# Type part of the first relational layer as six rows and one pass of one-hot rows, in place of a spread embedding tile

## The edit

The feature tile 6 is no longer filled. In each relation and combine of the first convolution, the type embeddings (high and low, 6 columns, and the same 6 once more from column 32) are multiplied by the seventh weight tile in two matmuls. ScalarE copies the 38 rows to `types_rows` in rounded form, VectorE replaces rows 32 to 37 by what the rounding lost, and one matmul for each node tile (or each half of the nodes) multiplies them by one-hot rows `nth` of 38 partitions. The type tile stands fifth in the order of the weights; the one-hot pass stands last. The step `embed` keeps only a memset.

```diff
+def feature_order(i):
+    k = list(range(RGCN_IN[i]))
+    return k if i > 1 else k[:EMB_AT] + [6] + k[EMB_AT:6]
...
@@ TensorE
+            def types_product(s, n, w):
+                q = acquire("types", s, banks=1)
+                pe.wait_ge(*at("embed operands"))
+                pe.wait_ge(*at("weights lo", n))
+                for b in range(2):
+                    last = mm(slot(q)[:TYPE_ROWS, :w], emh[:, :], pair(n, b), start=b == 0, stop=b == 1)
+                last.then_inc(*up("weights_used", "weights used", n))
+                G.same(("weights used", n), "filled", "types", s)
...
+                        if k0 == typed_k:
+                            types_product(s, first_tile[s] + k0, w)
+                            k0 += 1
+                            continue
...
+                            if typed_k and block_k[-1] == len(src) - 1:
+                                pe.wait_ge(*at("types lo", s))
+                                for t in range(ns):
+                                    m = rows_in(s, s0 + t)
+                                    last = mm(slot(qs[g])[:m, t * pitch:t * pitch + w],
+                                              nth[:, P * (s0 + t):P * (s0 + t) + m],
+                                              types_rows[:, typed_order[s] % 2, :w], start=False, stop=True,
+                                              skip_group_check=True)
...
-                elif kind == "embed":
-                    q = acquire(*s)
-                    pe.wait_ge(*at("embed operands",))
-                    for c in range(2):
-                        for a in range(2):
-                            last = mm(halves(q, TD)[:, c, :], emh[:, a, :], nth[:, HC * c:HC * c + HC],
-                                      start=a == 0, stop=a == 1)
...
@@ TensorE, combine
+                        if i == 1 and k == EMB_AT:
+                            types_product(s, n, 128)
+                            continue
...
+                    if i == 1:
+                        pe.wait_ge(*at("types lo", s))
+                        for half in range(2):
+                            last = mm(halves(q, 128)[:, half, :], types_rows[:, typed_order[s] % 2, :128],
+                                      nth[:, HC * half:HC * half + HC], start=False, stop=True, skip_group_check=True)
...
@@ ScalarE
+            def types_hi(s, w):
+                i = typed_order[s]
+                act.wait_ge(*at("filled", "types", s))
+                if i >= 2:
+                    act.wait_ge(*at("types used", i - 2))
+                A(types_rows[:, i % 2, :w], slot(fill_of["types", s])[:TYPE_ROWS, :w], ACT.Copy).then_inc(
+                    *up("types_hi", "types hi", s))
...
+                elif s[:2] == ("relation", 1):
+                    types_hi(s, s[4])
                 elif kind == "combine":
+                    if s[1] == 1:
+                        types_hi(s, 128)
...
@@ VectorE
+            def types_low(s, w):
+                i = typed_order[s]
+                q = fill_of["types", s]
+                dve.wait_ge(*at("types hi", s))
+                low = types_rows[32:TYPE_ROWS, i % 2, :w]
+                minus_hi(low, slot(q)[32:TYPE_ROWS, :w], low).then_inc(*up("types_lo", "types lo", s))
+                G.same(("types lo", s), "free", q)
```

More of the change, by code:

```diff
@@ L52 @@
 CLONES = 2
+TYPE_ROWS = 38
+EMB_AT = 4
 LOW_BY_PE = (2, 3, 4)
@@ L425, in weight_tiles @@
             f0 = RGCN_CHUNKS[i][c][0]
-            tiles = [(I[f"rel_{i}"][r, 128 * k:128 * k + 128, f0:f0 + w], 128, w) for k in range(RGCN_IN[i])]
+            tiles = [(I[f"rel_{i}"][r, 128 * k:128 * k + 128, f0:f0 + w], 128, w) for k in feature_order(i)]
             begin(s, tiles)
@@ L431, in weight_tiles @@
             f0 = RGCN_CHUNKS[i][c][0] + 128 * f
-            out[s] = [(I[f"root_{i}"][128 * k:128 * k + 128, f0:f0 + 128], 128, 128) for k in range(RGCN_IN[i])]
+            out[s] = [(I[f"root_{i}"][128 * k:128 * k + 128, f0:f0 + 128], 128, 128) for k in feature_order(i)]
         if s[0] == "combine_rows":
@@ L507, in build @@
                  "bounds_step", "bounds", "count_rows", "edge_sums", "graph", "pool_const", "pool_step",
-                 "x_added", "embed", "embed_hi", "mean_step", "log_counts", "log_mask",
+                 "x_added", "embed", "types_hi", "types_lo", "mean_step", "log_counts", "log_mask",
                  "repeats", "repeat_step", "clones", "degree_rows", "stage_root", "stage_step"]
@@ L662, in build @@
         ownf = sa("ownf", [P, NT], F32, 4 * NT)
-        nti = sb("nti", [R, N], I32, oprob)
-        ntf = sb("ntf", [R, N], F32, oprob + 2528)
-        nth = sb("nth", [R, NP], F32R, oprob + 2 * 2528)
+        nti = sb("nti", [TYPE_ROWS, N], I32, oprob)
+        ntf = sb("ntf", [TYPE_ROWS, N], F32, oprob + 2528)
+        nth = XA[:TYPE_ROWS, 6, 0, :]
         nodesf = sb("nodesf", [128, NP], F32, oprob + 3 * 2528)
         typed = sb("typed", [128, 2, NP], BF16, oprob + 4 * 2528)
[L669 to L672, removed]
+        oe = -(-(oprob + 4 * 2528 + 4 * NP) // 32) * 32
+        types_rows = sb("types_rows", [TYPE_ROWS, 2, WMAX], F32R, oe)
+        oe += 8 * WMAX
+        emf = sb("emf", [TD, R], F32, oe)
+        emh = sb("emh", [TD, TYPE_ROWS], F32R, oe + 32)
+        rid = sb("rid", [TYPE_ROWS, 1], F32, oe + 192)
+        rii = sb("rii", [TYPE_ROWS, 1], I32, oe + 224)
+        beyond = sb("beyond", [TYPE_ROWS, 1], F32, oe + 256)
+        assert oe + 288 <= oprob + 3 * tile_b + 2048
         assert base + oa <= nc.sbuf_usable_end, (base + oa, nc.sbuf_usable_end)
@@ L710, in source @@
                 return [(XA, k, 128) if k < 9 else (XB, k - 9, 128) for k in range(16)]
-            return [((XB if s[1] == 2 else XA), k, 128) for k in range(RGCN_IN[s[1]])]
+            return [((XB if s[1] == 2 else XA), k, 128) for k in feature_order(s[1])]
         def source_ready(s, k):
@@ L719, in source_ready @@
             if s[1] == 1:
-                return ("embed lo",) if k == 6 else ("input lo", 2, NT - 1)
+                return ("input lo", 2, NT - 1)
             c = next(c for c, (f0, w) in enumerate(RGCN_CHUNKS[s[1] - 1]) if f0 <= 128 * k < f0 + w)
@@ L779, in build @@
         combine_list = list(combine_order)
+        typed_order = {s: i for i, s in enumerate(x for x in STEPS if x[:2] in (("relation", 1), ("combine", 1)))}
         def agg_key(l, h, f):
@@ L835, in _ @@
                     k_to = len(src) - BY_ROWS if by_rows else k_to
-                    for k0 in range(k_from, k_to or len(src), 2):
+                    typed_k = EMB_AT if s[:2] == ("relation", 1) else None
+                    k0 = k_from
+                    while k0 < (k_to or len(src)):
+                        if k0 == typed_k:
+                            types_product(s, first_tile[s] + k0, w)
+                            k0 += 1
+                            continue
                         block_k = range(k0, min(k0 + 2, k_to or len(src)))
+                        k0 += 2
                         for g in mine:
                             s0, ns, pitch = gs[g]
-                            if k0 == 0:
+                            if block_k[0] == 0:
                                 qs.append(acquire("rows", s, g, banks=-(-ns * pitch // BANK)))
@@ L865, in _ @@
                                                   start=k == 0 and i == 0 and t * pitch % BANK == 0,
-                                                  stop=k == len(src) - 1 and i == 2, skip_group_check=True)
-                                if g == len(gs) - 1 and k < block_k[-1]:
+                                                  stop=k == len(src) - 1 and i == 2 and typed_k is None,
+                                                  skip_group_check=True)
+                                if g == len(gs) - 1 and (k < block_k[-1] or typed_k and k == len(src) - 1):
                                     last.then_inc(*up("weights_used", "weights used", n))
+                            if typed_k and block_k[-1] == len(src) - 1:
[5 more added lines that the diff above has]
+                                              types_rows[:, typed_order[s] % 2, :w], start=False, stop=True,
+                                              skip_group_check=True)
                             if block_k[-1] == len(src) - 1:
                                 last.then_inc(*up("psum_filled", "filled", "rows", s, g))
-                        if block_k[-1] == len(src) - 1:
+                        if block_k[-1] == len(src) - 1 and typed_k:
+                            G.same(("filled", "rows", s, len(gs) - 1), "types used", typed_order[s])
+                        elif block_k[-1] == len(src) - 1:
                             G.same(("filled", "rows", s, len(gs) - 1), "weights used", n)
@@ L1030, in _ @@
                        skip_group_check=True).then_inc(*up("psum_filled", "filled", *s))
-                elif kind == "embed":
-                    q = acquire(*s)
```

(58 more changed lines are left out.)

## The computation

```python
h = jnp.concatenate([x, node_emb[node_type]], axis=-1)      # 625 x (768 + 128)
h = jax.nn.relu(rgcn_conv(h, src, dst, edge_type, w_rel1, w_root1, b1))

def rgcn_conv(h, src, dst, edge_type, w_rel, w_root, bias):
    xw = jnp.einsum('nd,rde->rne', h, w_rel)                 # three relations, 896 x 896
    msg = xw[edge_type, src]
    ...
    agg = jax.ops.segment_sum(msg, dst, num_segments=num_nodes)
    return agg + h @ w_root + bias
```

## Baseline

| what | before |
|---|---|
| median of 3 runs | 1705.56 us |
| lowest and highest | 1702.25, 1707.59 us |
| span of the profiled execution | 1704.0 us |
| busy: PE, DVE, ACT, POOL | 1519.9, 842.4, 598.1, 532.0 us |
| first convolution, by the chain of waits | about 792 to 1100 us |
| PE busy from 900 to 970 us | 69.37 of 70.00 us, granted clock 1.00 |
| PE busy from 970 to 1040 us | 69.37 of 70.00 us, granted clock 1.00 |

### Its profile

The page is one execution under the profiler, slowest core; times in us unless marked ns, Lnnn a source line. Parts: engine busy times, 40 slices in busy tenths (PEclk is TensorE's granted clock), DMA queues, the critical chain, the costliest instruction groups (busy, mean ns, idle before and its releaser), DMA issues.

```text
span 1704.0 us, 26873 instructions
## 1 busy us (share of the span) xinstructions
PE 1519.9 (89%) x10095; PEld 1467.4 (86%) x10095; DVE 842.4 (49%) x2151; ACT 598.1 (35%) x1191; POOL 532.0 (31%) x635
## 2 busy tenths in 40 slices
PE   4978999998889999887999999999999998857787
PEld 3758988997879999887999999999999998756787
DVE  7787776325477742364532313141321315489743
ACT  3334554223344542222323232212223121258721
POOL 2235324242233332232213243323234131234322
PEclk9989999998999999997999999999999999869898
DMA  2322111123211111232112122112133222101122
GB/s 93 87 80 60 43 37 46 51 78 95 69 50 50 50 38 51 65 114 87 36 29 64 46 64 64 52 52 64 35 93 86 78 72 92 46 22 35 35 74 92
DMA packets 88988, 105.49 MB, mean 62 GB/s; under 512 B 9689, under 2 KB 80840, under 8 KB 88861
## 3 DMA queue, kind: packets, MB, share of 16 engines
q1 hardware_dynamic: 72850, 75.06, 15.4%
q10 hardware_dynamic: 16011, 28.73, 5.2%
HBM read 88.12 MB, written 11.78 MB: 59 GB/s over the span
## 4 chain that ended last, share of the span: by engine, by line
PE 63%; DVE 14%; issue 7%; ACT 7%; DMA 5%; POOL 3%; DVEq 1%; ACTq 0%; POOLq 0%
PE ps L863 36%; PE ps L1067 7%; PE ps L959 5%; PE ps L1049 4%; DVE junk L1943 3%; PE ps L916 2%; PE ps L1111 2%; DVE prob L1994 2%; DMA xl<-x_scratch 2%; PE ps L1088 2%; DMA xl<-in_x 1%; POOL pairs L1203 1%; PE ps L886 1%; DMA x_first<-in_x 1%; DVE Hg L1623 1%
## 5 line engine op out<-in xcount | busy, mean ns | idle before, releaser
L1203 POOL TENSOR_TENSOR pairs<-stage,pairs 128x256 fp32r<-128x256 f32 (+2 forms) x466 | 368.3, 809 | 780.5 <-ACT pairs L1286 779.2
L863 PE MATMUL ps<-pairs,XB 128*125 128x256 f32 (+2 forms) x2760 | 402.3, 306 | 19.1 <-issue 10.4
L863 PEld LDWEIGHTS ps<-pairs,XB 128*125 128x125 f32 (+1 forms) x2760 | 391.4, 193 | 22.4 <-issue 12.4
L863 PE MATMUL ps<-pairs,XA 128*125 128x256 f32 (+3 forms) x2505 | 359.5, 304 | 8.4 <-DVE asp L1943 3.0
L863 PEld LDWEIGHTS ps<-pairs,XA 128*125 128x125 f32 (+1 forms) x2505 | 353.0, 189 | 11.0 <-DVE asp L1943 3.2
L1286 ACT ACTIVATE pairs<-stage 128x256 fp32r<-128x256 f32 (+2 forms) x466 | 185.4, 423 | 502.8 <-PE ps L863 377.1
L1623 DVE TENSOR_TENSOR Hl<-ps,Hl 125x768 fp32r<-125x768 f32 (+3 forms) x57 | 43.6, 818 | 270.6 <-ACT Hl L1338 270.6
L959 PE MATMUL ps<-AT,Hg 125*128 125x314 f32 (+1 forms) x1080 | 165.0, 312 | 3.6 <-DVE rl L2031 3.6
L959 PEld LDWEIGHTS ps<-AT,Hg 125*128 125x128 f32 (+1 forms) x1080 | 159.9, 189 | 4.5 <-DVE rl L2031 3.7
L1244 POOL TENSOR_SCALAR prob<-prob,rden 125x625 f32<-125x625 f32 x80 | 86.6, 1083 | 206.6 <-DVE rden L2010 206.6
L916 PE MATMUL ps<-ident,prob 125*125 125x125 f32 x475 | 84.3, 319 | 39.7 <-POOL prob L1244 20.6
(11 more groups left out here) (225 smaller groups left out, 1689.2 us busy)
## 6 DMA issues: line engine op xcount, KB each, us to landing
stage<-in_W SPq DMA_DIRECT2D x210, 128.0 KB, 2.3
stage<-in_rel SPq DMA_DIRECT2D x99, 192.0 KB, 2.4
stage<-in_root SPq DMA_DIRECT2D x91, 64.0 KB, 1.8
x_scratch<-xo ACTq DMA_DIRECT2D x15, 375.0 KB
xl<-x_scratch ACTq DMA_DIRECT2D x15, 375.0 KB
stage<-in_rel SPq DMA_DIRECT2D x42, 128.0 KB, 2.1
stage<-in_root SPq DMA_DIRECT2D x12, 192.0 KB, 2.4
stage<-in_W SPq DMA_DIRECT2D x12, 192.0 KB, 2.4
```

The costliest lines, as they stand in the source:

```text
L863: last = mm(o, X[:rows, xi, a, P * (s0 + t):P * (s0 + t) + m], pair(n, b), start=k == 0 and i == 0 and t * pitch % BANK == 0, stop=k == le ...
L1203: nc.gpsimd.tensor_tensor(pair(n, 1), staged(n), pair(n, 0).bitcast(F32), ALU.subtract).then_inc(*up("weights_lo", "weights lo", n))
```

## Forecast, written ahead of the run

The prediction took TensorE to bound the first convolution: 15 us saved on matmuls, against waits of 17 us in relations and 28 us in combines, gave +30 us, 1735 us, with 8 in 10 between 1720 and 1749.

## On the chip

Slower: a run takes 3.9% more time than it did.

The kernel became 3.9% slower: 1770.19 us (median of 4 runs) against 1703.9 us, a ratio of 1.0389 with a 95% interval from 1.0366 to 1.0412. The profiled execution after spans 1763.6 us, against 1704.0 us before.

A forecast was written before the change was run, and what follows sets the result against it.

The forecast's parts named there:

- Waits in the combines: In seven combines, the one-hot pass waits for ScalarE's copy, which stands behind splits for the next five tiles: 28 us.
- Waits in the relations: In nine relations, ScalarE's copy stands ahead of a weight split; TensorE idles 1.9 or about 2.3 us: some 17 us.
- Two waits as the whole of the loss: In the first convolution, two waits are added, since ScalarE works in order: 17 us in relations, 28 in combines.
- a wait was priced at its own length: In the first convolution, waits counted as idle time only: some 17 us in relations, 28 us in combines.
- The saving: First convolution: fewer matmuls save 10.7 us in relations, 3 in combines, 1 more without the spread tile: about 15 us.
- The sum: Whole kernel: -15 saved, +17 waits in relations, +28 waits in combines, together +30 us, giving 1735 us.
- The way to the other side: Splits before the combine's copy finish sooner, GpSimd's relation tiles are ready; some 5 us of waits against 15 saved: 1696 us.

## Afterwards

### Why the prediction was right in direction and too small

It said 1735 us, slower by 30 us, within 1720 to 1749; the kernel took 1770.19 us, slower by 66. The main cause of the outcome is where the new work stands in engines that work strictly in order. Three pieces of it were moved, with not an instruction of the arithmetic changed: ScalarE's copy of the type rows in the combines, the same copy in the relations, and VectorE's low half of the type rows. That took the kernel from 1770.19 to 1701.54 us. Misplaced, they made TensorE idle for 48.0 us more than before the change, and the idle time lowered its clock, which cost 22.9 us more. On the order within these engines the Trainium skill has a sentence ("TensorE: Matmul & The Clock Gate", section "Architectural detail: the array is 16× 32×32, not 1× 128×128"): ScalarE's and VectorE's queues are strict FIFO. The trace agrees: VectorE sat idle for 17.70 us at one wait while counts that needed nothing from it stood behind. The steps:

- **Waits in the combines, 28 us predicted: right in cause, a little large.** ScalarE's copy of the type rows stood behind its splits of later weights. TensorE waited 24.2 us for it: 1.8 to 1.9 us in the first combine of a chunk of columns (2.7 predicted), 4.6 in the middle one (4) and 4.3 to 5.4 in the last (5.4). With that copy alone moved forward the kernel took 1737.3 us, and the wait was 0.
- **Waits in the relations, 17 us predicted: right in cause, near in size.** The copy stood ahead of the splits of the last two weight tiles. The waits were 15.7 us in all, about 2.1 each in 384 columns (2.3 predicted) and 1.6 in 256 (1.9). With those splits alone moved ahead of the copy they were 0 and the kernel took 1753.23 us.
- **Two waits as the whole of the loss: this step failed. It left out VectorE, about 7 us of waiting.** The prediction followed the new instructions of ScalarE and asked what stood behind them, but not those of VectorE. There the low half of the type rows stood ahead of 12 us of column counts (15.6 us as they then ran), which the next step's transposes need. TensorE waited 10.4 us for the mean matrix, where it had waited 3.4 us for other work of VectorE. With the low half alone moved behind the counts the kernel took 1758.77 us.
- **It failed most in that a wait was priced at its own length, with nothing for the clock: 22.9 us.** The sum held no term for TensorE's clock, which had stood at 1.00 from 900 to 1040 us before the change. After it, behind waits of 4.6 and 7.3 us the granted clock was 0.50 (1.2 of 2.4 GHz) for some 4 us of work, and then 1.00 again; 60 matmuls that took 8.99 us elsewhere took 10.49 to 11.39 us behind the four long waits in the combines. In the first relation the clock was at 0.50 when the stretch began. With a wait of 2.15 us in that relation it stayed there until 806 us; before the change it was 1.00 from 797.3 to 804 us, and with the splits moved so that this wait was gone it was 1.00 from 800 to 804 us. These are single traces, and no run took this one wait out alone. The price is the busy time of the same 1604 matmuls, 258.4 us as changed and 235.5 us with the three pieces moved: 22.9 us, nearly half as much again as the 48 us of idle time that the change added. That the waits lower the clock is shown by the copy in the combines moved alone: without the waits, the 84.0 us of relation sums behind them went back to 75.4 us.
- **The saving, 15 us predicted: this term was mis-sized.** In the traces it is 241.8 - 235.5 = 6.3 us of busy time, and about half of that is clock again: weighted by the granted clock, the work is 235.9 us before and 232.9 us with the three pieces moved, some 3 us less (an estimate from windows of 1 us). What was dropped was sized well: 181 matmuls, about 28.5 us at the rates of the trace before (27 predicted). What was added was priced like ordinary matmuls, at 12 to 13 us for 91; with the three pieces moved they are busy for 21.9 us, 0.24 us each.
- **The sum.** Predicted -15 + 17 + 28 = +30. In the traces: -6.3 (busy time saved) + 48.0 (idle) + 22.9 (clock) = +64.6 us for the first convolution. The idle time comes near the 45 us predicted partly by luck: the two waits foreseen were 39.9 us and not 45, the mean matrix added 7.0, and the combines' waits for GpSimd's low halves, also not in the sum, 3.0 (5.5 against 2.5); other short waits shrank by 1.9. So the forecast fell short by the clock (22.9 us) and by the saving (8.7 us) and, on balance, by only 3.0 us of waiting.
- **The way to the other side**, on which the splits would be done sooner than in the old trace and the low halves ready, did not happen: 24.2 and 15.7 us were waited for.

The three moves made alone gave back 32.9, 17.0 and 11.4 us, 61.3 in all, and together 68.6. The 7.3 us between the two are not clear of the scatter, with intervals of 4 to 9 us to either side on each time, so whether they are worth more together is not shown.

### What to carry to other kernels

When new work is given to an engine that runs its list in order, ask two things for every engine that gets some, not for the first one only: what stands ahead of it that is later than it needs to be, and what stands behind it that was running ahead. TensorE waited 4.6 us for a copy of 0.25 us in one place, and 7.3 us for counts that stood behind a subtraction of 0.55 us in another.

On a stage that TensorE fills, price a wait of several microseconds at more than its length: here 48 us of idle time took another 22.9 us by the clock. A wait of 2 us is not safely free either: in the first relation, where the clock was low at the start, it stayed low for 9 us longer once there was such a wait in it.

A trade of many matmuls for fewer is to be priced with rows of matmuls of the new shape. The kernel before had such a row nearby, its four matmuls of the spread tile, with 3 rows of contraction and 314 columns, which took 0.34 us each from start to start (1.41 us for the four). It has to be read with its clock, 0.50. At that clock the relation sums, 125 rows and the same 314 columns, took 0.26 us each.

### What the runs showed of the hardware that was not expected

**A matmul with 38 rows of contraction cost more than one with 128.** The timeline of the kernel with all three moves, in a relation of 384 columns:

```profile
824.01 2.26 PE L894 MATMUL ps<-pairs,XA 128*125 128x384 f32 x12
...
826.19 0.29 PEld L905 LDWEIGHTS ps<-types_rows,XA 38*125 38x125 f32 x2 [0.25 <-issue]
826.20 0.61 PE L905 MATMUL ps<-types_rows,XA 38*125 38x384 f32 x2
...
826.74 2.04 PEld L894 LDWEIGHTS ps<-pairs,XA 128*125 128x125 f32 x12 [0.26 <-issue]
826.74 2.36 PE L894 MATMUL ps<-pairs,XA 128*125 128x384 f32 x12
```

From start to start the twelve matmuls of 128 rows take 2.19 us, 0.18 each, and the two of 38 rows 0.54 us, 0.27 each. The weight load stands still for 0.25 us on going to 38 rows, and for 0.26 us on coming back. What is lost seems to go by the change and not by the matmul: four such matmuls in a row in 256 columns took 0.66 us in the changed kernel, where four of 128 rows take 0.47 (315 of them stood 0.118 us apart in the kernel before). That is 0.19 us more for the group, and for the group of two above it is 0.18 us. That fewer rows save nothing is what the Trainium skill says of the weight load ("TensorE: Matmul & The Clock Gate", section "LDWEIGHTS (loading the stationary operand)"): its time goes by the columns of the weights and not by the contraction. The trace agrees: a load of 38 rows and 125 columns took 182 ns, one of 128 rows 187. Why the load stops at the change was not tried.

**VectorE's counts took twice as long beside GpSimd's splits.** One piece took 0.80 to 0.81 us alone, and 1.62 us at 831.16 in the kernel after, while GpSimd worked on these three tiles:

```profile
829.90 3.75 POOL L1249 TENSOR_TENSOR pairs<-stage,pairs 128x384 fp32r<-128x384 f32 x3 [19.67 <-ACT pairs L1332]
```

In the kernel before, the pieces that ran beside GpSimd's splits took 1.61 to 1.64 us too, and those two splits 1.37 us each in place of 1.00. So the late start of the counts cost more than the shift itself: they took 11.7 us before (811.31 to 822.98) and 15.6 us after (830.03 to 845.63), since they now ran beside the splits that had been held up as well. That GpSimd was the cause is read from the overlap in time, and no run took it apart.
